# Attention scores of a graph network: the running segment maximum and the logits kept in PSUM

## The edit

`seg_upto` and `logit` move into PSUM bank 0: `logit` to partitions 32 to 63, `seg_upto` to partitions 64 to 95, beside the turned scores on partitions 0 to 31. The old buffer of `logit` stays in SBUF under the name `raw`, for the values in front of the leaky relu. Order, waits and sizes stay as they are. ScalarE's exponential reads `logit` and so reads PSUM now.

```diff
-        logit, seg_upto, seg_max, weight = (AR(33544 + 512 * t, 512)[0:BT] for t in range(4))
+        raw, seg_max, weight = (AR(33544 + 512 * t, 512)[0:BT] for t in (0, 2, 3))
...
         PSf = PS[:, :, :].rearrange("p b f -> p (b f)")
+        logit, seg_upto = (PS[BT * t:BT * t + BT, 0, :] for t in (1, 2))
...
                 link(v_.tensor_copy(seg_upto.rearrange("t (h e) -> t h e", h=H), b))
-                link(v_.tensor_tensor_scan(logit, starts, seg_upto, FAR, ALU.add, ALU.max))
+                link(v_.tensor_tensor_scan(raw, starts, seg_upto, FAR, ALU.add, ALU.max))
                 dve.wait_ge(s["scores_turned"], n + 1)
-                link(v_.tensor_tensor(logit, logit, PS[0:BT, 0, :], ALU.add))
+                link(v_.tensor_tensor(raw, raw, PS[0:BT, 0, :], ALU.add))
                 dve.sem_inc(s["scores_taken"])
-                link(v_.scalar_tensor_tensor(logit, logit, SLOPE, logit, ALU.mult, ALU.max))
+                link(v_.scalar_tensor_tensor(logit, raw, SLOPE, raw, ALU.mult, ALU.max))
                 link(v_.tensor_tensor_scan(seg_upto, starts, logit, FAR, ALU.add, ALU.max))
```

## The computation

```python
xw = (x @ W).reshape(n, H, FH)                    # H = 4 heads of FH = 32
al_s = jnp.einsum('nhf,hf->nh', xw, a_src)
al_d = jnp.einsum('nhf,hf->nh', xw, a_dst)
e = jax.nn.leaky_relu(al_s[src] + al_d[dst], 0.2)  # a score for each edge and head
m = jax.ops.segment_max(e, dst, num_segments=n)
ee = jnp.exp(e - m[dst])
den = jax.ops.segment_sum(ee, dst, num_segments=n)
out = jax.ops.segment_sum((ee / den[dst])[:, :, None] * xw[src], dst, num_segments=n)
```

## Baseline

| | |
|---|---|
| median of 3 runs | 7096.43 us (7095.65 to 7097.07) |
| the profiled execution: its time, its span | 7122.59 us, 7120.8 us |
| busy: PE, DVE, ACT, POOL | 76%, 70%, 30%, 47% of the span |
| the chain that ended last, by engine | POOL 43%, issue 14%, PE 3%, DVE 3% |
| the two stretches of gathers and batches | about 2,892 to 4,796 us and 5,043 to 6,932 us |

### One profiled run, no edit

The page is one execution under the profiler, slowest core; times in us unless marked ns, Lnnn a source line. Parts: engine busy times, 40 slices in busy tenths (PEclk is TensorE's granted clock), DMA queues, the critical chain, the costliest instruction groups (busy, mean ns, idle before and its releaser), DMA issues.

```text
span 7120.8 us, 96786 instructions
## 1 busy us (share of the span) xinstructions
PE 5377.1 (76%) x33473; PEld 4161.9 (58%) x33473; DVE 5001.0 (70%) x15778; ACT 2117.4 (30%) x3520; POOL 3334.2 (47%) x3274
## 2 busy tenths in 40 slices
PE   6999979898898887377676777765277777767773
PEld 5999968787786664245454554543155555554552
DVE  7999964785882335577767777766477777777776
ACT  3555544544474443111111111112111111111111
POOL 1222100000000001777777777774777777777773
PEclk9999999999999998688888888887688888888886
DMA  4323267676889960345454544542354544545553
GB/s 146 136 118 136 122 242 255 229 261 213 289 271 215 224 143 26 83 124 126 111 124 111 126 120 117 125 118 52 78 126 112 126 124 115 125 110 126 125 122 87
DMA packets 1103555, 1021.75 MB, mean 143 GB/s; under 512 B 467063, under 2 KB 957709, under 8 KB 1098870
## 3 DMA queue, kind: packets, MB, share of 16 engines
q1 hardware_dynamic: 998150, 790.99, 38.5%
q0 software_dynamic: 104976, 225.47, 13.4%
HBM read 569.77 MB, written 346.75 MB: 129 GB/s over the span
## 4 chain that ended last, share of the span: by engine, by line
POOL 43%; issue 14%; PE 3%; DVE 3%; DMA 0%; ACT 0%; SPq 0%; POOLq 0%; DVEq 0%; ACTq 0%
POOL arena L831 41%; POOL arena L839 2%; PE PS L1310 1%; POOL segment_terms L812 1%; PE PS L1306 0%; PE PS L1447 0%; POOL arena L817 0%; PE PS L1289 0%; PE PS L1388 0%; DVE arena L2146 0%; DVE arena L2147 0%; DVE arena L2242 0%; DVE arena L2241 0%; DVE arena L2233 0%; PE PS L1282 0%
## 5 line engine op out<-in xcount | busy, mean ns | idle before, releaser
L831 POOL DMA_INDIRECT arena<-table,arena x2944 | 2893.7, 983 | 897.0 <-issue 897.0
L1178 PE MATMUL PS<-count_pieces,node_halves 128*128 128x512 f32 (+1 forms) x4704 | 1085.5, 388 | 70.8 <-DVE count_pieces L1781 36.4
L1034 ACT ACTIVATE arena<-PS 128x396 f32<-128x396 f32 (+1 forms) x1078 | 527.4, 491 | 2038.9 <-PE PS L1388 2031.2
L2043 DVE TENSOR_SCALAR arena<-shift 128x128 bf16<-128x128 bf16 x9408 | 1065.4, 220 | 3.3
L1401 PE MATMUL PS<-X,arena 128*128 128x396 bf16 x5952 | 1037.3, 331 | 0.0
L1178 PEld LDWEIGHTS PS<-count_pieces,node_halves 128*128 128x128 f32 x4704 | 858.3, 189 | 242.0 <-issue 37.3
L1388 PE MATMUL PS<-arena 128*128 128x132 f32 x6272 | 952.1, 318 | 2.6 <-DVE arena L2030 2.6
L1366 PE MATMUL PS<-ident,arena 128*32 128x128 f32 x392 | 101.3, 412 | 1123.6 <-DMA arena<-table,arena 1123.6
L1388 PEld LDWEIGHTS PS<-arena 128*128 128x128 f32 x6272 | 916.0, 226 | 46.3 <-issue 2.8
L1117 PE MATMUL PS<-arena 128*128 128x49 bf16 x7936 | 804.8, 278 | 24.1 <-DVE arena L1619 21.7
L1401 PEld LDWEIGHTS PS<-X,arena 128*128 128x128 bf16 x5952 | 569.8, 97 | 418.3 <-issue 3.2
(11 more groups left out here) (372 smaller groups left out, 4932.8 us busy)
## 6 DMA issues: line engine op xcount, KB each, us to landing
arena<-counts SPq DMA_DIRECT2D x315, 896.0 KB, 4.8
segment_sums<-arena SPq DMA_DIRECT2D x96, 2176.0 KB, 10.8
counts<-arena SPq DMA_DIRECT2D x31, 3136.0 KB, 9.4
arena<-table,arena POOLq DMA_INDIRECT x2944
vec<-edge_rows SPq DMA_DIRECT2D x192, 64.0 KB
arena<-counts SPq DMA_DIRECT2D x21, 448.0 KB, 3.3
table<-arena SPq DMA_DIRECT2D x2, 3332.0 KB, 14.1
arena<-table SPq DMA_DIRECT2D x2, 3332.0 KB, 15.0
```

The source lines that it names most:

```text
L831: g_.indirect_dma_start(out=ring[n % RING][:, i, :], out_offset=None, in_=table_d[j][:, :], in_offset=bass.IndirectOffsetOnAxis(ap=other[: ...
L1034: c_.activation(out_rows[:, g:g + width, 0:SW], PS[:, 4 + m % 2, 0:width * SW].rearrange("p (t f) -> p t f", f=SW), ACT.Copy)\
L1178: last = t_.matmul(PS[:, 2 + g % 2, 0:w].rearrange("p (u r) -> p u r", r=CK), X2[:, blk, t, :], PC[:, n % 3, 0:units(g), b, :], start=(blk ...
L2043: last = v_.tensor_scalar(spots[t][:, b, :], block_at[:, t, :], float(b + 1), None, ALU.is_equal)
```

## Timing with the edit

Faster: a run takes 0.87% less time than it did.

The changed kernel takes 7034.82 us (median of 6 runs, 7032.2 to 7040.39), the kernel before 7096.04 us (6 runs, 7087.58 to 7099.02). The ratio is 0.9913 with a 95% interval of 0.9903 to 0.9924: 61 us or 0.87% faster, where 57 us were forecast. The profiled executions are farther apart, 7122.6 and 7033.5 us; where the other 28 us are is the more instructive half of this case.

The account below looks back on a forecast made before the run. GpSimd's gathers were taken as the bound, VectorE only holding some of them. The terms -27.0 - 22.8 - 11.9 + 5 give -57 us, so 7096.4 becomes 7039 us, range 7022 to 7064.

Parts of the forecast that it names:

- Lines 2006 and 2011: -27.0 and -22.8 us: The two scans of `score`: with one operand in PSUM they stop holding gathers, saving 27.0 and 22.8 us.
- Line 2005: -11.9 us, taken from its speed: The copy in `score`: writing to PSUM it stops holding gathers, saving 11.9 us; bounds 0 and -11.9.
- VectorE's extra time is hidden: The copy may take 0.1 us more; VectorE's 10.7 us idle time in a batch hides this: 0 us.
- Line 2010: +5 us (14 in place of 8.6), by the fixed 4.54 us: Leaky relu, starting 4.54 us behind a batch's last gather, still holds gathers: 14 us lost, bounds -8.6 and +37.
- Line 2011's loss would go with the others by itself: Second scan: its 22.8 us would mostly go with the losses of lines 2005 and 2006, which shift GpSimd.
- Lines 2043 and 2039: nothing: Gathers lose 18.8 and 3.5 us beside these lines; the sum has no change for them.
- The four long gathers: Gathers of about 6 us each beside line 2053, excess 20.3 us, cause unknown, left out of the sum.
- (B): Copy still holds gathers, or line 2010 meets them early: 7051, up to 7072 us; chance 0.09.
- (C): Only the copy's hold is real, the scans' long gathers are something else: 11.9 saved, 7085 us; chance 0.02.
- (D): GpSimd is held as before, or the saving is lost at lines 2010, 2039, 2043: 7090 to 7100 us; chance 0.05.
- (E): Slower: VectorE becomes the bound because PSUM operands and outputs slow the six lines: 7190 us; chance 0.05.
- rival A: Scans and copy free, line 2010 between its bounds: 7026 to 7055 us, likeliest 7039; chance 0.79.

Follow-up runs that it names:

- e1: Kernel before, with only the copy and first scan (lines 2005, 2006) through PSUM; logit and the second scan stay in SBUF: 7067.63 us, ratio 0.9946.
- e2: Changed kernel, with the copy and first scan put back in SBUF; logits and running maximum stay in PSUM: 7089.33 us, ratio to before 0.9965.
- e5: Changed kernel plus one unused scan per batch, both operands in SBUF: 7049.77 us, ratio to before 0.9939.
- e6: Changed kernel plus one unused scan per batch, second operand in PSUM: 7028.78 us, ratio to before 0.9914.
- e4: Changed kernel, with the copy reading its columns in the order they lie, without stride (wrong results): 7048.66 us, ratio to before 0.9909.
- e7: Changed kernel, with the long backward scan of `far_groups` given its operand in PSUM: 7027.29 us, ratio to before 0.9905.

## Review

### Why the prediction was right, and where not

- **GpSimd is the bound and VectorE matters only by holding it.** Shown. In all 14 traces the profiled time less the gathers' losses is 6997 to 7018 us, while the time itself goes from 7013 to 7253.
- **Lines 2006 and 2011: -27.0 and -22.8 us.** Right. Both became 0, and e1 and e2 switch them one at a time. That the operand's memory does it, and not the scan's length, is shown by e5 against e6.
- **Line 2005: -11.9 us, taken from its speed.** It became 0. The rule of the Trainium skill (VectorE: DVE Perf Modes, "The perf-mode tier table") that stood beside this term, that a PSUM operand keeps a copy out of the modes with two ports, agrees with the trace: no copy into PSUM holds a gather (60 start in its first 0.45 us), and without the stride it takes 692 ns where the copy within SBUF takes 406. But the second half of that step failed: the copy takes 1.07 us, not 0.70. The estimate scaled line 2070, which reads without a stride. Read with its stride it is another 0.37 us.
- **VectorE's extra time is hidden.** Shown by e6: 1.2 us more in a batch, and no cost that its interval of 10 us to each side can tell.
- **Line 2010: +5 us (14 in place of 8.6), by the fixed 4.54 us.** Mis-sized: it is 7.8 us. The step that failed is its premise, that VectorE waits for the turned scores in nearly every batch: it does not in 38 of 47 (before, in 11). That is mostly the longer copy, since with the plain one of e4 it waits in 66 of 98 batches again. The instruction starts 5.4 to 5.6 us behind the last gather in 51 of the 98 batches, and gathers start at 5.0 and 6.25; in 39 batches it meets one, which loses 0.2 us on average (0.07 to 0.45), not 0.12 in nearly all 98. The bounds of the term held.
- **Line 2011's loss would go with the others by itself.** Wrong as a side remark, without weight in the sum: e1 keeps 13.8 us of it. Nor does the scan fall "between gathers", as the prediction has it: in 62 batches of before a gather starts in line 2011 and loses nothing, and line 2013, which has two operands in SBUF, loses nothing because its 88 gathers start over 1.0 us into it.
- **Lines 2043 and 2039: nothing.** Mis-sized by 12 us: 22.3 became 10.2. Part of it may be chance of phase, since kernels with the same `spot` lose 9 to 20 us there (after, e2); no run tells why.
- **The four long gathers "have no part in the sum".** The prediction kept them out, called the cause unknown and guessed that they are the 21 of 26 us by which the profiled run was slow. By their times they are holds by `spot`; no experiment controls their number, and 4 against 0 of them are 20 us of the 89 between the two profiled runs.

So the sum of terms came out as -61.7 for the three edited lines, -0.8 for line 2010, -12 for 2043 and 2039: 74.5 us of short losses in the profiled runs, where 57 were forecast; the mean of line 832 fell to 950 ns and not 964. The median moved by 61. Only profiled executions can be split into terms, so how these 61 us divide is not known, and that they lie 4 us from the forecast is partly luck: the two mis-sized terms, 18 us together with the same sign, do not show in them. Rivals B to E are set aside by their own signs: no gather is lengthened in the copy and only one takes over 1.3 us in the leaky relu (B), e2 gains (C), the scans hold nothing and `spot` loses less than before (D), and line 832 still waits for nothing but issue (E). One bound in the prediction does not follow from its terms: line 2010's upper bound (+37) puts the end of rival A at 7072, where 7055 stands; the 7072 is counted under B.

### What to carry to other kernels

Where GpSimd issues indirect DMAs back to back and sets the time, VectorE's cost there is not its busy time but which instructions read two operands from SBUF, or copy from SBUF to SBUF; put the starts of the one beside the timeline of the other and add up what the gathers take over their median. Moving one operand into PSUM removed the hold; the scans kept their time (1.21 and 1.22 us), the strided copy did not (0.60 and 1.07). Two engines that run in lock turn a shift of half a microsecond into hits or misses, so a phase read from the old trace is worth only the bounds.

### What the runs showed of the hardware

- A gather kept out by a scan with two operands in SBUF ends 0.76 us after the scan does; one held by the long scan lost 3.2 us of a scan of 3.61 us. A gather takes 0.945 us, so the hold ends about 0.2 us before the scan does, and gathers that start over 1.0 us into a scan of 1.21 lose nothing. With an operand in PSUM the hold is gone (0.95 us, e7).
- A strided f32 copy (every fourth float) of 512 columns into PSUM takes 1066 ns, without the stride 692; within SBUF 596 and 406.
- Back-to-back instructions of VectorE (49 bf16 compares within SBUF) can keep one gather out for all 5.1 us of a run, in five cases for two runs in succession (9.0 to 10.2 us). How often this happens differs between executions and above all between chips (0 to 5 times, or 23 to 38), and it makes up most of the difference in time between the profiled executions: less all losses, all 14 are at 6997 to 7018 us.
